# Gated cross-attention and FFN: where group 1's key and value scales are summed, and in which steps the FFN's weights are converted

**Profile.** How to read it: one execution, slowest core, us unless ns; L and a number is a source line. 1 busy time by engine, 2 the same in 40 slices (tenths; PEclk the granted TensorE clock), 3 DMA queues, 4 the chain that set the end, 5 groups by cost and what they waited for, 6 DMA issues and landing times.

```text
span 1060.6 us, 19976 instructions
## 1 busy us (share of the span) xinstructions
PE 1019.3 (96%) x7842; PEld 569.6 (54%) x7842; DVE 685.5 (65%) x1374; ACT 456.7 (43%) x917; POOL 235.5 (22%) x245
## 2 busy tenths in 40 slices
PE   4889999999998999999999999999999999999995
PEld 2455555555554555555555555555555555555542
DVE  5856677777578665765466556665556664555678
ACT  5777676676532343233334332244433323333322
POOL 1355565565604000210001200210000400000013
PEclk9999999999999999999999999999999999999998
DMA  7648655445355432444313643234333443223111
GB/s 276 217 155 286 209 163 186 160 132 158 103 176 200 96 87 96 159 130 136 107 56 112 198 138 122 78 121 120 126 117 118 131 136 115 62 96 134 69 37 60
DMA packets 90219, 142.61 MB, mean 134 GB/s; under 512 B 31248, under 2 KB 64016, under 8 KB 79504
## 3 DMA queue, kind: packets, MB, share of 16 engines
q1 hardware_dynamic: 90128, 141.34, 41.5%
HBM read 94.11 MB, written 25.17 MB: 112 GB/s over the span
## 4 chain that ended last, share of the span: by engine, by line
PE 86%; DVE 10%; ACT 2%; issue 2%; DMA 1%; SPq 0%; DVEq 0%; ACTq 0%
PE pa L1295 42%; PE py L1295 29%; PE av L1408 5%; PE pp L1391 3%; PE ps L1375 2%; PE py L1466 2%; PE pp L1375 2%; DVE q L897 1%; DVE wq L897 1%; DVE sc L943 1%; DVE row_max L941 1%; DVE sc L937 1%; DVE sc L954 1%; DVE xn L1053 1%; DMA xacc<-in_x 1%
## 5 line engine op out<-in xcount | busy, mean ns | idle before, releaser
L1295 PE MATMUL pa<-xT,wq 128*128 128x512 f16 x1536 | 344.4, 380 | 10.2 <-DVE q L897 7.5
L1295 PE MATMUL py<-wd,att 128*128 128x512 f16 x1488 | 336.2, 379 | 0.7 <-issue 0.7
L1295 PEld LDWEIGHTS pa<-xT,wq 128*128 128x128 f16 x1536 | 146.1, 98 | 192.0 <-issue 25.9
L1295 PEld LDWEIGHTS py<-wd,att 128*128 128x128 f16 x1488 | 143.2, 98 | 159.2 <-issue 1.1
L677 ACT ACTIVATE q<-pa 128x512 f16<-128x512 f32 x128 | 75.7, 591 | 264.8 <-PE pa L1295 264.8
L976 DVE SCALAR_TENSOR_TENSOR xacc<-py,f_y,xacc 128x512 f32<-128x512 f32 x128 | 95.7, 748 | 124.2 <-PE py L1295 124.2
L728 ACT ACTIVATE att<-av 128x256 f16<-128x256 f32 x256 | 80.8, 384 | 145.8 <-PE av L1408 145.3
L967 DVE SCALAR_TENSOR_TENSOR att<-av,att 128x256 f16<-128x256 f32 x256 | 93.5, 418 | 67.1 <-ACT att L728 66.9
L897 DVE SCALAR_TENSOR_TENSOR q<-pa,q 128x512 f16<-128x512 f32 x128 | 87.9, 686 | 58.7 <-ACT q L677 55.9
L1295 PE MATMUL pa<-wv,cT 128*128 128x128 f16 x1536 | 96.2, 219 | 0.0
L1295 PEld LDWEIGHTS pa<-wv,cT 128*128 128x128 f16 x1536 | 89.8, 98 | 0.9
(11 more groups left out here) (131 smaller groups left out, 1064.9 us busy)
## 6 DMA issues: line engine op xcount, KB each, us to landing
wq<-kept_q SPq DMA_DIRECT2D x24, 1024.0 KB, 7.1
wd<-kept_d SPq DMA_DIRECT2D x23, 1024.0 KB, 4.8
v_dup<-v_nat SPq DMA_DIRECT2D x128, 128.0 KB, 2.4
raw_d<-in_wdT SPq DMA_DIRECT2D x8, 1024.0 KB, 10.2
kept_q<-wq SPq DMA_DIRECT2D x8, 1024.0 KB, 8.0
kept_d<-wd SPq DMA_DIRECT2D x8, 1024.0 KB, 5.2
raw_q<-in_wqT SPq DMA_DIRECT2D x7, 1024.0 KB, 5.4
wk<-kept_k SPq DMA_DIRECT2D x24, 256.0 KB, 7.3
```

Source lines behind the costliest of these rows:

```text
L1295: last = pe.matmul(out, stationary(a, i), moving(b, i), start=(i == 0 and (a, b) == PASSES[0]), stop=(i == count - 1 and (a, b) == PASSES[ ...
```

**Old kernel.**

| | before |
|---|---|
| median of 3 runs (lowest, highest) | 1061.7 us (1060.66, 1061.91) |
| the profiled execution | 1062.54 us, span 1060.6 us |
| TensorE matmuls busy | 1019.3 us, 96% of the span |
| TensorE weight loads busy | 569.6 us, 54% |
| VectorE busy | 685.5 us, 65% |
| ScalarE busy | 456.7 us, 43% |
| GpSimd busy | 235.5 us, 22% |
| mean granted TensorE clock | 0.994 |
| chain that ended last | PE 86%; DVE 10%; ACT 2%; issue 2%; DMA 1% |

**Reference program.**

```python
def reference(x, ctx, g_xattn, g_ffn, Wq, Wk, Wv, Wd, qweight, scale, zero, bias):
    # x, ctx: (32, 64, 512); 32 query heads in 8 key/value groups, head size 128
    x = x + tanh(g_xattn[0]) * attention(layernorm(x), ctx, ctx, Wq, Wk, Wv, Wd)   # causal softmax
    x = x + tanh(g_ffn[0]) * ffn(layernorm(x), qweight, scale, zero, bias)
    return x

def ffn(x, qweight, scale, zero, bias):            # qweight: (512, 384) int32
    p = qweight.reshape(512, 128, 3)
    v = stack([p[:, :, 0] & 63, p[:, :, 0] >> 6 & 63, p[:, :, 1] & 63, p[:, :, 2] & 63], axis=2)
    w = (v.reshape(512, 512) - zero) * scale
    return einsum('bsk,nk->bsn', x, w) + bias
```

**Patch.** On TensorE, the partition sums of group 1's key and value weights are issued between the two halves of the first V product and no longer behind it. On VectorE, the scales made from them are computed ahead of the split of group 1's first query weights and no longer behind `v_part(0)`. The four calls of `ffn_weight` are issued in steps 9 and 10, two in each, where they were in steps 8 and 9; `second_rows` and `ffn_rows` stay in step 8.

```diff
@@ VectorE
             ctx_factors(0)
             k_part(0)
             weight_scale(1, slice(0, 1))
+            weight_scale(1, slice(1, 3))
             dve.wait_ge(w_mul_ok, 3)
             for h in range(2):
                 high(wq[:, 1, HI, h, :, :], raw_q[:, 1, h, :, :], w_mul[:, 1, 0:1], wq_hi)
                 split_wq(1, h)
             v_part(0)
-            weight_scale(1, slice(1, 3))
             dve.wait_ge(const_ok, 1 + HPG)
...
                     if n == GROUPS and j == 0:
                         second_rows()
-                    if n in (GROUPS, GROUPS + 1) and j % 2 == 1:
-                        ffn_weight(2 * (n - GROUPS) + j // 2)
+                    if n in (GROUPS + 1, GROUPS + 2) and j % 2 == 1:
+                        ffn_weight(2 * (n - GROUPS - 1) + j // 2)
                 if n == GROUPS:
                     ffn_rows()
@@ TensorE
             v_unit(0, range(TILES // 2))
             pe.wait_ge(w_exp_ok, 2)
             weight_norms(0, 0, 6)
-            v_unit(0, range(TILES // 2, TILES))
             pe.wait_ge(w_exp_ok, 3)
             weight_norms(1, 2, squares_done(1) - 2)
+            v_unit(0, range(TILES // 2, TILES))
```

**Outcome.** The kernel needs nearly the same time, 0.46% less.

| | before | after |
|---|---|---|
| median (lowest, highest) | 1062.1 us (1060.66, 1063.94), 6 runs | 1057.17 us (1056.51, 1058.45), 6 runs |
| ratio of the runs | 1 | 0.9954, 95% interval 0.9941 to 0.9967 |
| the profiled execution | 1062.54 us, span 1060.6 us | 1056.85 us, span 1054.9 us |
| VectorE busy | 685.5 us | 682.1 us |
| mean granted TensorE clock | 0.994 | 0.995 |

The kernel is faster by 4.93 us by the medians, 3.5 to 6.3 us by the interval of the ratio.

A forecast was written before the change was run, and what follows sets the result against it. TensorE, busy 96% of the span, was taken to set the time, so only its waits could be won back. The sum was 1061.7 - 4.6 + 0.3 - 0.3 = 1057.1 us, range 1055.3 to 1060.2.

The forecast's parts named there:

- 4.6 us won by moving the conversions: Step 9, TensorE: the 2.98 us wait for the second query sums and about 1.6 us of slow restart should both go.
- 0.3 us of that taken back by contention: Around step 9: added contention from the earlier bias additions may take back 0.3 us.
- 0.3 us won by moving the partition sums: Step 0: scores come 1.2 us earlier without the 2.16 us scale wait, but later queues leave 0.3 us gained.
- the clock as a term of its own: Step 9, behind the wait: 7 matmuls at 0.45 us each against 0.22, partly at the lower clock, cost about 1.6 us.
- the strongest way to the other side: Step 11's softmax 3 us later, TensorE stopping there, V's later end costing 1 to 2 us: 1064 us; slower 0.04.

**Why the sum came out right and its terms did not.**

The forecast was 1057.1 us, from three terms: 4.6 us won by moving the conversions, 0.3 us of that taken back by contention, and 0.3 us won by moving the partition sums. The median was 1057.17 us, 4.93 us under that of the kernel before (ratio 0.9954, interval 0.9941 to 0.9967).

**The main cause.** The two conversions taken out of step 8 are the gain. They had held VectorE from 327.74 to 336.59 us, with two other results of 1.3 us among them, 7.5 us of conversion in all. VectorE came to the masking of step 9's scores 5.98 us after TensorE had begun step 9's query products, and now comes 1.07 us after. It has time to spare: it stands idle for 2.5 us waiting for TensorE, and then 0.75 us for ScalarE's copy of the first query sums. So of the 4.91 us by which masking comes earlier, 0.86 are of no use, and VectorE has the second query sums of step 9 ready 4.05 us earlier. TensorE's fourth query product starts 0.15 us behind that before and 0.14 after. As marks in the traces serve VectorE's copies of the key sums, one in each step. With the conversions moved alone, the stretch between the two key copies around this place shortened by 4.05 us, exactly as with the whole change, and the kernel took 1058.18 us against 1061.82 before, a ratio of 0.9959 to 0.9981. With one of the four conversions put back into step 8, masking came 3.33 us after the query products, and 1.4 of the 4.05 us were lost.

**Why step 8 and not step 9.** The prediction noted that step 9 carries two conversions without such a wait, and gave no reason. The first conversion of step 8 took 5.3 us, beside four subtractions on GpSimd for the low parts of the normalised tokens (327.25 to 332.56 us); the other three took 2.2 to 2.3 us each with GpSimd idle, as do all four in their new places. So 3.0 us of the 7.5 were this slowing. With only that conversion left in step 8, but behind the step's last result and clear of GpSimd's subtractions, it took 2.2 us. That GpSimd is the cause is read from the overlap; no run moved its subtractions alone.

**The step that failed: the clock as a term of its own.** The prediction read a 2.98 us wait and then matmuls at 0.45 us each where others took 0.22, and added 1.6 us for the slow restart. The wait and the slow clock (0.50 granted) were both there, and both went. But the slow product ran while TensorE would have waited anyway: VectorE had the second query sums ready at 344.60 us, and the fourth product began at 344.75. When the pause was filled with matmuls whose sums are never read, the clock stayed at 1.00, a 1.56 us wait for VectorE stood in place of the slow product, and the stretch took 34.92 us against 34.91. So the fall of the clock cost nothing that these traces show (0.01 us). The term came near the truth in size because VectorE's second query sums came 4.3 us after the first ones, 1.7 us more than the 2.6 us that a product takes at full speed, and the slow matmuls happened to fill that time. Counted rightly, the gain is one delay, 4.05 us, and not 3.0 of waiting and 1.6 of clock.

**The step that failed: 0.3 us taken back by added contention.** The prediction put 0.3 us on the bias additions of GpSimd, which start earlier now, and assumed that the wait would otherwise be gone. TensorE still waits 0.65 us at the fourth product, and contention is in it: beside GpSimd's additions (331.76 to 336.90 us) a subtraction of the row maxima on VectorE took 1.28 us, where the same one takes 0.69 with GpSimd idle. The Trainium skill, "GPSIMD Engine Reference", section 1 "Specifications", has the SBUF interfaces of GpSimd shared with VectorE, with contention, among others, for VectorE's instructions that have two SBUF inputs; the trace agrees in that this subtraction has two and the row maximum beside it, with one, stayed at 0.69 us. But the change added none of it. In the kernel before the additions lay beside the same work, and two instructions took 0.89 and 0.81 us where they take 0.69 and 0.42 alone, the same 0.59 us in all. From the first query subtraction to the second it was 4.31 us before and is 4.33 after. So nothing was taken back against before; what the 4.6 us left out is the 0.65 us wait that remains.

**The later place of the conversions cost nothing, as forecast.** From key copy to key copy, the stretch with the two conversions of step 9 took 30.27 us before and after, and the next stretch, which now holds the two of step 10 and also step 11's query products with FFN products between them, 36.96 and 36.95 us. The wait in step 11, which the prediction named as the strongest way to the other side, did not come.

**The step that failed: 0.3 us from the partition sums.** The prediction saw that a 2.16 us wait for the scale would go, that the queues behind V would move later, and that VectorE would give most of the lead back. It gave back all: from the first key copy to the second it took 22.54 us against 22.44. The waits are 0.41 us for the squares and 2.00 us at the fourth query product, which waited 0.40 before. With the partition sums moved alone the kernel took 1062.62 us, 1.0002 to 1.0020 of before. The 0.3 us did not follow from the prediction's own steps: with the first query sums 0.2 us later and VectorE pacing from there, nothing is gained. Those sums in fact came 0.22 us earlier (9.26 against 9.48 from the key copy), and that was lost too. Beside GpSimd's work, two instructions of VectorE's softmax took 0.89 and 1.25 us where they took 0.69 and 1.13, and VectorE's second query sums came 0.10 us later. A further gate lay behind: with 1.2 us less in ScalarE's queue ahead of the first query copy, the second key copy came at 20.63 us, 1.91 us earlier, and TensorE lost it all again before the third, in 2.58 us of waiting for the low parts of the projection weights from GpSimd, where it had waited 0.76.

**What stays open.** From the first key copy to the last, the traces account for 4.1 us, and the medians differ by 4.93. The interval of the ratio (3.5 to 6.3 us) holds the traces' number. The part ahead of the change varies by itself: the first key copy, up to which the edits touch nothing, stood between 34.44 and 36.81 us in seven profiled executions. The agreement of forecast and median to 0.1 us is then partly luck: the traces' 4.1 us give 1058.0 us by the times of before, inside the stated range.

**What to carry to other kernels.**

A wait and a slow stretch behind it are not two prices until the next wait is looked at: find when the next releaser was ready, and if the slow work ends no later than that, the slowness was free. Follow the late engine to the last thing that it releases, and not to the first, when its backlog is to be priced; here the second release, 4.05 us late, carried the whole number. Ask also what runs beside a block of work before pricing it: the same conversion took 5.3 us beside GpSimd and 2.2 without. And when a wait in front of a queue is removed, read the ends of all queues behind it: in step 0 two more gates, VectorE's subtraction of the second query sums and GpSimd's last low part of the projection weights, stood within the width of the wait that was removed.

**What the runs showed of the hardware that was not expected.**

TensorE's granted clock fell after some pauses and not after others. It fell after pauses of 2.98 us (0.50 in the 3.06 us behind) and 2.58 us (0.56 in the 3.4 us behind), and stayed at 1.00 after pauses of 2.16, 2.00, 1.56 and 0.65 us. It can fall within the pause: its mean was 0.91 in the 2.58 us one. At the end of the kernel before, three pauses of 2.23, 1.06 and 1.20 us with 0.6 us of matmuls between them also brought it to 0.50. After the 2.58 us pause twelve matmuls took 4.20 us in place of 2.75, and again little of it counted: the next thing in TensorE's order started at 31.02 us from the first key copy, against 30.79 with the whole change, where it had waited 0.96 us for ScalarE.
